# Block sums as dense rows, x added in PSUM, gamma spread later, fewer warming products: a change to an eight-core block attention and GRU kernel

## The chip, the cores and the metric

The kernel runs on the 8 cores of one Trainium2 chip. The time is device microseconds of the slowest core, from start to end of one execution. The program is the same on all cores; cores 0, 2, 4 and 6 each take one of the four batch rows, and the four odd cores run it on zeros.

## What is computed

For each batch row, `x` is [512, 512] in f32 (T rows, D columns). Two layers follow each other, each with a residual:

```python
# layer 0, seen by one batch row
block_repr = x.reshape(8, 64, 512).sum(axis=1)
keys = block_repr @ Wk.T
keys = keys / sqrt(mean(keys**2) + 1e-6) * rms_weight
attn = softmax(keys @ cond[1])                      # over the 8 blocks
proj = (attn @ block_repr) @ Wo.T                   # one row, same for all of x
y = x + proj
x1 = x + (y - mean(y)) / sqrt(var(y) + 1e-6) * ln_gamma + ln_beta
# layer 1: a GRU over the 512 rows of x1, hidden size 512, start state cond[b]
out = x1 + gru(x1)
```

The GRU is solved for all 512 steps at once by sweeps over the whole sequence (an input sweep, five coarse, one mid, four fine, one final), each of 8 items: 4 chunks of 128 hidden units by 2 segments of 256 steps.

## The kernel before, in words

`cond_resid_gru` writes the stream of each engine by hand, with a semaphore for each kind of result. All matrices are tiled by 128 partitions: `x_sb` holds x as N = 4 tiles of 128x512, a block of 64 rows being half a tile; Wk, Wo, W_ih and W_hh are held as C = 4 chunks. PSUM is eight banks of 128x512 f32, `p_rn[0..2]` and `p_z[0..4]`; `p_x` names two of them for layer 0 (`p_x[0]` is `p_z[3]`, `p_x[1]` is `p_z[2]`).

The queue of SyncE (SP) loads the four x tiles (L268), Wk (L269), Wo (L270), W_ih (L272) and W_hh (L274), in this order. ScalarE's queue loads the small rows (beta, gamma, q, the rms weight, the start state, the biases; L337 to L343).

Layer 0 on TensorE (PE), from L671 on, in the order of its stream:
- 14 warming products (L677: 128x256 f16 on a blank tile, to `p_rn[0]`, read by nobody).
- Block sums (L681 to L688): for each x tile and each of 4 column classes, 128 columns of x as the stationary operand against `sel`, [128, 2], which picks the halves. This gives the block sums already transposed, 32 columns of `p_x[0]`. A warming product stands behind each but those of the last tile. VectorE copies them to `brT` (L482).
- beta and gamma are spread over 128 partitions by products of one row (L691, L692). VectorE adds beta to x for the later residual, `xb` (L488); ScalarE copies gamma (L349). Then 8 warming products.
- Keys (L697): `brT` against Wk, 4 chunks accumulated in `p_x[1]`. An f32 product shows in the trace as two records.
- Values (L704): `brT` against Wo, in `p_z[1]`. Meanwhile ScalarE squares the keys (L351) and takes the root, and VectorE dots them with q times the rms weight (L493) and makes the scores (`score_b`, L502).
- The score product (L710) behind the values, 8 warming products, the softmax on VectorE and ScalarE (L505 to L511), the transpose of the exponentials (L714), a warming product, and the projection (L719) of the values by the exponentials, 8 rows deep, one product, to `p_x[1]`. Then 44 warming products.
- VectorE makes y for each tile, projection times the reciprocal of the exponentials' sum plus x, from `p_x[1]` (L526), takes moments with bn_stats and bn_aggr (L532, L535), and normalises in two steps (L544 subtracts the mean and multiplies by gamma, L549 scales by 1/std and adds `xb`, giving x1). The order is sums 0 and 1, moments 0 and 1, sum 2, normalising 0 and 1, sum 3, moments 2 and 3, normalising 2 and 3.
- PE turns each x1 tile (L727, four transposes), with 5 warming products behind each of the first two, and ScalarE copies it to `x1T` (L363). The tiles 2 and 3 are turned behind the first item of the input sweep.

The input sweep (L774) starts when x1 tiles 0 and 1 are in `x1T` and W_ih has landed. Coarse and fine sweeps (L804) and the mid sweep follow. PE's stream there, the other engines' orders (written by `steps`, which interleaves their parts by fixed lags) and the check of convergence at the end are not in the change, but for the number `consts` waits for.

Of the kernel before, what the change touches and what calls it, by code (L numbers as in the profile page):

```python
# [20 lines left out]
P = 128  # L21
ALU = mybir.AluOpType
# [8 lines left out]
SUM_BLOCKS = 8  # L31
# [9 lines left out]
WARM = (14, 8, 8, 1, 44, 28)  # L41
# [6 lines left out]
def cond_resid_gru(nc, x, h0, q, rms_w, wkT, woT, ln_g, ln_b, w_ih, w_hh, b_ih, b_hh, out):  # L48
    T, D = x.shape
# [10 lines left out]
    with ExitStack() as ctx:  # L60
# [29 lines left out]
        sel = sb("sel", [P, PER])  # L90
# [24 lines left out]
        gi = sb("gi", [P, C, GATES, T])  # L115

# [19 lines left out]
        def halves(t):  # L136
# [19 lines left out]
        turn_banks = [p_z[3], p_z[4], p_z[3], p_z[2]]  # L156
        out_banks = [p_z[1], p_z[2], p_rn[0], p_rn[1]]

        (wk_in, wo_in, wih_in, whh_in, rows_in, norm_in, bias_in, id_zero, id_made, consts, q_made, beta_wide, gamma_wide, br_done,
         br_ready, keys_done, key_sq, key_dot, key_rms, key_inv, score_made, score_wide, score_out, score_sb,  # L160
         top_made, low_made, exp_made, den_inv, exp_turned, exp_ready, values_done, values_out, proj_done, xb_ready, whh_diff_ready, steps_far, far_ready, far_within,
         y_ready, stats_ready, mv_ready, std_ready, rstd_ready, xg_ready, x1_ready, x1_turned, x1T_ready, starts,
# [5 lines left out]
            "wk_in wo_in wih_in whh_in rows_in norm_in bias_in id_zero id_made consts q_made beta_wide gamma_wide "  # L168
            "br_done br_ready keys_done key_sq key_dot key_rms key_inv score_made score_wide score_out score_sb "
            "top_made low_made exp_made den_inv exp_turned exp_ready values_done values_out proj_done xb_ready "  # L170
            "whh_diff_ready steps_far far_ready far_within y_ready stats_ready mv_ready std_ready rstd_ready "
            "xg_ready x1_ready x1_turned x1T_ready starts brz_ready whh16_ready whh_low_ready at_mid_ready "
            "rn_done z_done z_ready seeded grz_ready r_ready gi16_ready base_high_ready base_low_ready "
            "ident16_made rhn_ready base_n_ready npre_ready n_ready add_ready h_ready d_ready moved_ready "
            "sq_ready still_ready still_sum still_read flag_ready out_turned out_ready out_stored warm_ready "
            "r_products r_grz r_rz r_rhn r_npre r_n r_add r_new r_moved r_sq r_still r_h r_sum r_read r_turned "
            "r_out r_stored").split()]
# [84 lines left out]
        with nc.Block() as block:  # L262
# [73 lines left out]
            def _(act):  # L336
# [11 lines left out]
                act.wait_ge(gamma_wide, 1)  # L348
                act.copy(gamma_b[:], p_z[1][:]).then_inc(norm_in, 16)  # L349
# [9 lines left out]
                act.copy(values[:], p_z[1][0:SUM_BLOCKS, :]).then_inc(values_out, 1)  # L359

# [107 lines left out]
            def _(dve):  # L468
                dve.memset(blank[:], 0.0).then_inc(warm_ready, 1)  # L469
                dve.memset(eps_col[:], EPS).then_inc(consts, 1)  # L470
                dve.memset(sel[0:P // 2, 0:1], 1.0).then_inc(consts, 1)
                dve.memset(sel[P // 2:P, 0:1], 0.0).then_inc(consts, 1)
                dve.memset(sel[0:P // 2, 1:2], 0.0).then_inc(consts, 1)
                dve.memset(sel[P // 2:P, 1:2], 1.0).then_inc(consts, 1)
# [26 lines left out]
                dve.wait_ge(consts, 7)  # L501
# [9 lines left out]
                dve.reciprocal(softs[:, 2:3], softs[:, 1:2]).then_inc(den_inv, 1)  # L511
                dve.wait_ge(exp_turned, 1)
                dve.tensor_copy(exp_rows[:], p_x[0][0:SUM_BLOCKS, 128:128 + P]).then_inc(exp_ready, 1)
# [9 lines left out]
                dve.wait_ge(proj_done, 1)  # L523
                dve.wait_ge(den_inv, 1)
# [12 lines left out]
                def normed(n):  # L537
# [5 lines left out]
                    for m in (n, n + 1):  # L543
                        dve.scalar_tensor_tensor(out=y[:, m, :], in0=y[:, m, :], scalar=mv[:, m, 0:1], in1=gamma_b[:],  # L544
                                                 op0=ALU.subtract, op1=ALU.mult).then_inc(xg_ready, 1)
# [6 lines left out]
                summed(0)  # L552
                summed(1)
                moments(0)
                summed(2)
                normed(0)
                summed(3)
# [113 lines left out]
            def _(pe):  # L671
# [9 lines left out]
                pe.wait_ge(consts, 7)  # L681
# [10 lines left out]
                pe.matmul(p_z[1][:], ones_row[0:1, :], norm_rows[:, 1, :], start=True, stop=True).then_inc(gamma_wide, 1)  # L692
# [9 lines left out]
                pe.wait_ge(norm_in, 48)  # L702
                for c in range(C):
# [18 lines left out]
                def turn_x1(n):  # L722
                    pe.wait_ge(x1_ready, n + 1)
                    if n >= 2:
                        pe.wait_ge(x1T_ready, n - 1)
# [251 lines left out]
```

## Time and profile before

| what | us |
|---|---|
| median of 3 runs | 251.04 |
| lowest to highest | 250.91 to 251.79 |
| the profiled execution's own time | 250.81 |
| its span, slowest core | 249.1 |
| TensorE busy | 239.3 (96%) |
| VectorE busy | 187.6 (75%) |
| ScalarE busy | 171.1 (69%) |
| GpSimd busy | 117.6 (47%) |
| TensorE in the chain that ended last | 61% |

The span runs from the first to the last instruction of a core; the execution's own time is 1.7 us more. TensorE's busy share counts warming products too. "PE" is TensorE's products and "PEld" its loads of stationary operands. A row of the timeline merges neighbouring records of the same line.

### The profile page before, as it was taken

The numbers are of one execution on the slowest core, as the hardware profiler recorded it, in microseconds if no ns is written. First come the engines' busy times: TensorE is split into PE (matmuls) and PEld (weight loads), VectorE is DVE, ScalarE is ACT, GpSimd is POOL, SyncE is SP. The second block draws the span as 40 slices with busy tenths as digits, with TensorE's granted clock in tenths as the row PEclk, the third lists the DMA queues.
The fourth block names the chain that finished last, engine by engine and source line by source line (L and its number), as shares of the span: only waits on it lengthen the run. The fifth ranks groups of instructions, "written<-read, shape, count | busy, mean of one in ns | idle before, by whom it ended". The sixth has DMA issues, their size and how long they took to land.

```text
span 249.1 us, 5353 instructions; the slowest of 8 cores (247.9 to 249.1 us)
## 1 busy us (share of the span) xinstructions
PE 239.3 (96%) x1800; PEld 196.5 (79%) x1800; DVE 187.6 (75%) x409; ACT 171.1 (69%) x502; POOL 117.6 (47%) x170
## 2 busy tenths in 40 slices
PE   8999999999999999999999999987999999999992
PEld 7931478888888888888888888875888888888781
DVE  1141597245767899999999989878888888888885
ACT  2003322464886987777778758896988888888982
POOL 1000000222232444444444419998777767777971
PEclk9657999999999999999999999999999999999998
DMA  6999910000000000000000000000000000000013
GB/s 146 294 321 351 341 74 0 3 0 0 1 3 0 0 3 0 5 1 0 3 3 0 1 3 1 3 0 0 4 1 3 0 4 1 0 3 3 0 43 128
DMA packets 3087, 10.87 MB, mean 44 GB/s; under 512 B 738, under 2 KB 738, under 8 KB 2804
## 3 DMA queue, kind: packets, MB, share of 16 engines
q1 hardware_dynamic: 2592, 10.49, 12.9%
q8 instruction: 14, 0.23, 0.4%
q10 hardware_dynamic: 468, 0.05, 0.2%
q14 instruction: 13, 0.11, 0.1%
HBM read 9.49 MB, written 1.05 MB: 42 GB/s over the span
## 4 chain that ended last, share of the span: by engine, by line
PE 61%; DVE 13%; ACT 5%; issue 4%; POOL 3%; ACTq 0%; POOLq 0%; DVEq 0%
PE p_rn L804 24%; PE p_z L804 11%; PE p_rn L774 11%; PE p_z L774 6%; PE p_rn L795 3%; PE p_rn L793 3%; DVE p_rn L593 2%; DVE p_rn L602 2%; DVE h L624 2%; PE p_rn L786 1%; PE p_z L786 1%; ACT y L387 1%; DVE wih_sb L578 1%; POOL d L316 1%; DVE xb L647 1%
## 5 line engine op out<-in xcount | busy, mean ns | idle before, releaser
L306 POOL TENSOR_TENSOR add<-wo_sb,x_sb 128x256 f32<-128x256 f32 x96 | 69.9, 729 | 69.7 <-ACT x_sb L422 50.1
L804 PE MATMUL p_rn<-d,whh 128*128 128x256 f16 x320 | 56.0, 273 | 2.9 <-POOL d L316 2.8
L804 PE MATMUL p_rn<-h,whh 128*128 128x256 f16 x320 | 54.8, 273 | 0.0
L422 ACT ACTIVATE x_sb<-p_rn 128x256 f32<-128x256 f32 x96 | 36.8, 383 | 12.3 <-DVE p_rn L590 4.4
L804 PE MATMUL p_z<-d,whh 128*128 128x256 f16 x160 | 43.6, 272 | 0.0
L804 PE MATMUL p_z<-h,whh 128*128 128x256 f16 x160 | 43.6, 272 | 0.0
L391 ACT ACTIVATE wk_sb<-p_rn 128x256 f32<-128x256 f32 x80 | 30.8, 385 | 14.8 <-PE p_rn L804 14.4
L602 DVE TENSOR_TENSOR p_rn<-p_rn,gi 128x256 f32<-128x256 f32 x88 | 38.0, 431 | 2.8
L804 PEld LDWEIGHTS p_rn<-d,whh 128*128 128x128 f16 x320 | 29.5, 98 | 11.5 <-POOL d L316 8.2
L624 DVE TENSOR_TENSOR_SCAN h<-p_z,h,add 128x256 f16<-128x256 f32 x48 | 35.8, 746 | 0.1
L804 PEld LDWEIGHTS p_rn<-h,whh 128*128 128x128 f16 x320 | 31.0, 98 | 4.2 <-DVE h L624 0.4
L404 ACT ACTIVATE p_z<-p_z 128x256 f32<-128x256 f32 x80 | 31.8, 398 | 0.0
L624 DVE TENSOR_TENSOR_SCAN h_cur<-p_z,h_cur,add 128x256 f32<-128x256 f32 x40 | 29.7, 742 | 2.0 <-POOL add L306 2.0
L290 POOL CAST gi_sb<-gi 128x512 f16<-128x512 f32 x8 | 4.9, 611 | 55.3 <-DVE gi L569 55.3
L403 ACT ACTIVATE wo_sb<-p_z 128x256 f32<-128x256 f32 x80 | 30.8, 385 | 0.0
L774 PE MATMUL p_rn<-x1T,wih_sb 128*128 128x256 f32 x128 | 29.0, 380 | 0.2 <-issue 0.2
L316 POOL TENSOR_TENSOR d<-h_cur,h 128x256 f16<-128x256 f32 x40 | 27.1, 676 | 0.7 <-DVE h_cur L624 0.4
L774 PEld LDWEIGHTS p_rn<-x1T,wih_sb 128*128 128x128 f32 x128 | 24.2, 190 | 3.6 <-issue 0.4
L596 DVE TENSOR_TENSOR p_rn<-p_rn,wk_sb 128x256 f32<-128x256 f32 x40 | 17.2, 431 | 9.8 <-ACT wk_sb L391 9.6
L593 DVE SCALAR_TENSOR_TENSOR p_rn<-p_rn,bhh_sb,wk_sb 128x256 f32<-128x256 f32 x48 | 22.6, 472 | 2.5 <-ACT y L387 2.2
L677 PE MATMUL p_rn<-blank 128*128 128x256 f16 x125 | 19.7, 302 | 1.1 <-DVE blank L469 1.1
L677 PEld LDWEIGHTS p_rn<-blank 128*128 128x128 f16 x125 | 15.4, 126 | 5.4 <-issue 2.3
(140 smaller groups left out, 413.3 us busy)
## 6 DMA issues: line engine op xcount, KB each, us to landing
wih_sb<-w_ih SPq DMA_DIRECT2D x4, 768.0 KB, 16.1
whh_sb<-w_hh SPq DMA_DIRECT2D x4, 768.0 KB, 22.1
x_sb<-x SPq DMA_DIRECT2D x4, 256.0 KB, 4.8
wk_sb<-wkT SPq DMA_DIRECT2D x1, 1024.0 KB, 10.8
wo_sb<-woT SPq DMA_DIRECT2D x1, 1024.0 KB, 13.2
out<-xb SPq DMA_DIRECT2D x4, 256.0 KB, 2.1
norm_rows<-ln_b ACTq DMA_DIRECT2D x1, 2.0 KB
norm_rows<-ln_g ACTq DMA_DIRECT2D x1, 2.0 KB
```

Source lines behind the costliest of these rows:

```text
L306: pool.tensor_tensor(add[:, i % SLOTS, :], zc[:, i % SLOTS, :], nt[:, i % SLOTS, :], ALU.mult).then_inc(add_ready, 1)
L316: pool.tensor_tensor(d16[(i // ITEMS + 1) % 2][:, chunk(i), cols], states_out(i)[:, chunk(i), cols], at_mid[:, chunk(i), cols], ALU.subtra ...
L391: act.activation(rs[:, i % SLOTS, :], products_r(i), ACT.Sigmoid).then_inc(r_ready, 1)
L403: act.activation(zc[:, i % SLOTS, :], pre, ACT.Sigmoid, scale=-1.0)
L404: act.activation(update(i), pre, ACT.Sigmoid).then_inc(z_ready, 1)
L422: act.activation(nt[:, i % SLOTS, :], products_n(i), ACT.Tanh).then_inc(n_ready, 1)
L593: dve.scalar_tensor_tensor(out=products_n(i), in0=products_n(i), scalar=b_n, in1=r, op0=ALU.add, op1=ALU.mult).then_inc(rhn_ready, 1)
L602: dve.tensor_tensor(products_n(i), products_n(i), gi[:, chunk(i), GATE_N, seg(i)], ALU.add).then_inc(npre_ready, 1)
L624: dve.tensor_tensor_scan(states[:, chunk(i), s.start + 1:s.stop + 1], update(i), add[:, i % SLOTS, :], states[:, chunk(i), s.start:s.start ...
L677: pe.matmul(place[:, 0:L], blank[:, 0:P], blank[:], start=True, stop=True)
L774: last = pe.matmul(places[g], wih_sb[:, h, columns(g)], x1T[:, h, s], start=(h == 0 and g != GATE_N), stop=(h == C - 1), skip_group_check= ...
L804: last = pe.matmul(places[g], whh16[:, h, columns(g)], states_of(i, h)[:, h, s], start=False, stop=(n == C - 1), skip_group_check=True)
```

## The change

Seven edits, all in layer 0.

1. `sel` becomes [128, 4, 8], with a one for each tile in the two columns of its blocks (a memset of all and eight small ones, in place of four). The block sums are four products, one for a tile, with `sel[:, n, :]` stationary and the whole tile of 512 columns moving, accumulated as 8 rows in `p_x[1]`. ScalarE copies the rows to `block_rows`, a part of `gi`, and PE turns them by four transposes of 8x128 into `p_x[0]`.
2. x is added by PE: for each tile a product of x by the identity, and on top of it the projection, in a bank of the tile's own (`y_banks`). The products of tiles 0 and 1 by the identity stand in the front stage, those of 2 and 3 ahead of their projections. VectorE's four sums L526 go.
3. bn_stats and the first normalising step read the PSUM bank.
4. The reciprocal of the exponentials' sum is multiplied into `exp_rows` when they are copied.
5. The score product stands ahead of the last Wo chunk, in place of behind it.
6. gamma's product stands behind the Wo product, to `y_banks[2]`, and ScalarE's copy of it behind the copy of the values.
7. The warming products: 14 at the start as before; none among the block sums; 4 in place of 8 ahead of the keys; none in place of 8 behind the score product; 2 in place of 1 ahead of the projection; none in place of 44 behind it; 3 in place of 5 behind a turn; 28 near the end as before.

```diff
-WARM = (14, 8, 8, 1, 44, 28)
+WARM = (14, 4, 2, 3, 28)
...
-        sel = sb("sel", [P, PER])
+        sel = sb("sel", [P, N, SUM_BLOCKS])
+        block_rows = gi[0:SUM_BLOCKS, 0, 0, :]
+        y_banks = [p_rn[1], p_rn[2], p_z[4], p_z[2]]
-        turn_banks = [p_z[3], p_z[4], p_z[3], p_z[2]]
+        turn_banks = [p_z[3], p_rn[1], p_z[3], p_rn[2]]
...
-                act.wait_ge(gamma_wide, 1)
-                act.copy(gamma_b[:], p_z[1][:]).then_inc(norm_in, 16)
+                act.wait_ge(rows_done, 1)
+                act.copy(block_rows[:], p_x[1][0:SUM_BLOCKS, :]).then_inc(rows_out, 1)
...
                 act.copy(values[:], p_z[1][0:SUM_BLOCKS, :]).then_inc(values_out, 1)
+                act.wait_ge(gamma_wide, 1)
+                act.copy(gamma_b[:], y_banks[2][:]).then_inc(norm_in, 16)
...
-                dve.memset(sel[0:P // 2, 0:1], 1.0).then_inc(consts, 1)
...
+                dve.memset(sel[:], 0.0).then_inc(consts, 1)
+                dve.wait_ge(consts, 2)
+                for n in range(N):
+                    dve.memset(sel[0:P // 2, n, PER * n:PER * n + 1], 1.0).then_inc(sel_made, 1)
+                    dve.memset(sel[P // 2:P, n, PER * n + 1:PER * n + 2], 1.0).then_inc(sel_made, 1)
...
-                dve.tensor_copy(exp_rows[:], p_x[0][0:SUM_BLOCKS, 128:128 + P]).then_inc(exp_ready, 1)
+                dve.tensor_scalar(exp_rows[:], p_x[0][0:SUM_BLOCKS, 128:128 + P], softs[0:SUM_BLOCKS, 2:3], None,
+                                  ALU.mult).then_inc(exp_ready, 1)
...
-                def summed(n):
-                    dve.scalar_tensor_tensor(out=y[:, n, :], in0=p_x[1][:], scalar=softs[:, 2:3], in1=x_sb[:, n, :],
-                                             op0=ALU.mult, op1=ALU.add).then_inc(y_ready, 1)
...
-                        dve.wait_ge(y_ready, m + 1)
-                        dve.bn_stats(stats[:, m, :], y[:, m, :]).then_inc(stats_ready, 1)
+                        dve.wait_ge(proj_done, m + 1)
+                        dve.bn_stats(stats[:, m, :], y_banks[m][:]).then_inc(stats_ready, 1)
...
-                        dve.scalar_tensor_tensor(out=y[:, m, :], in0=y[:, m, :], scalar=mv[:, m, 0:1], in1=gamma_b[:],
+                        dve.scalar_tensor_tensor(out=y[:, m, :], in0=y_banks[m][:], scalar=mv[:, m, 0:1],
...
                 for n in range(N):
                     pe.wait_ge(x_in[n], 16)
-                    for c in range(C):
-                        col = c * SUM_BLOCKS + n * PER
-                        last = pe.matmul(p_x[0][:, col:col + PER], x_sb[:, n, c:D:C], sel[:], start=True, stop=True)
-                        if n < N - 1:
-                            warm(1)
+                    last = pe.matmul(p_x[1][0:SUM_BLOCKS, :], sel[:, n, :], x_sb[:, n, :], start=(n == 0),
+                                     stop=(n == N - 1))
+                last.then_inc(rows_done, 1)
+                pe.wait_ge(id_made, 1)
+                pe.matmul(y_banks[0][:], ident[:], x_sb[:, 0, :], start=True, stop=False)
+                pe.wait_ge(rows_out, 1)
+                for c in range(C):
+                    last = pe.transpose(p_x[0][:, c * SUM_BLOCKS:c * SUM_BLOCKS + SUM_BLOCKS], block_rows[:, c:D:C],
+                                        ident[0:SUM_BLOCKS, 0:SUM_BLOCKS])
                 last.then_inc(br_done, 1)
                 pe.wait_ge(norm_in, 32)
                 pe.matmul(p_z[0][:], ones_row[0:1, :], norm_rows[:, 0, :], start=True, stop=True).then_inc(beta_wide, 1)
-                pe.matmul(p_z[1][:], ones_row[0:1, :], norm_rows[:, 1, :], start=True, stop=True).then_inc(gamma_wide, 1)
+                pe.matmul(y_banks[1][:], ident[:], x_sb[:, 1, :], start=True, stop=False)
                 warm(WARM[1])
...
                 for c in range(C):
+                    if c == C - 1:
+                        pe.wait_ge(score_wide, 1)
+                        pe.matmul(p_x[0][:, 64:64 + SUM_BLOCKS], score_b[:], ident[0:SUM_BLOCKS, 0:SUM_BLOCKS],
+                                  start=True, stop=True).then_inc(score_out, 1)
                     last = pe.matmul(p_z[1][0:SUM_BLOCKS, :], brT[:, c, :], wo_sb[:, c, :], start=(c == 0),
                                      stop=(c == C - 1))
                 last.then_inc(values_done, 1)
...
+                pe.matmul(y_banks[2][:], ones_row[0:1, :], norm_rows[:, 1, :], start=True, stop=True
+                          ).then_inc(gamma_wide, 1)
                 pe.wait_ge(exp_made, 1)
                 pe.transpose(p_x[0][0:SUM_BLOCKS, 128:128 + P], soft[:, 2, :], ident[:]).then_inc(exp_turned, 1)
-                warm(WARM[3])
+                warm(WARM[2])
                 pe.wait_ge(values_out, 1)
                 pe.wait_ge(exp_ready, 1)
-                pe.wait_ge(key_dot, 1)
-                pe.matmul(p_x[1][:], exp_rows[:], values[:], start=True, stop=True).then_inc(proj_done, 1)
-                warm(WARM[4])
+                for n in range(N):
+                    if n == 2:
+                        pe.wait_ge(norm_in, 48)
+                    if n == 3:
+                        pe.wait_ge(key_sq, 1)
+                        pe.wait_ge(key_dot, 1)
+                    if n >= 2:
+                        pe.matmul(y_banks[n][:], ident[:], x_sb[:, n, :], start=True, stop=False)
+                    pe.matmul(y_banks[n][:], exp_rows[:], values[:], start=False, stop=True).then_inc(proj_done, 1)
...
                     turn_x1(n)
-                    warm(5)
+                    warm(WARM[3])
```

## Rows read from the trace of the kernel before

**Rows 1.** The cores of the profiled execution: span, mean granted TensorE clock.

```profile
core 0: 248.5 us, clock 1.000
...
core 7: 249.1 us, clock 0.968
```

**Rows 2.** The chain that ended last, core 7: start us, length us, what.

```profile
35.32 0.76 DVE x L549
...
36.13 0.66 PE p_z L727 x4
...
37.50 3.69 PE p_rn L774 x16
```

**Rows 3.** Timeline of core 7, front stage, TensorE: start us, length us, what.

```profile
10.03 1.87 PE L686 MATMUL p_z<-sel,x_sb 128*128 128x2 f32 x8
...
11.82 2.07 PE L691 MATMUL p_z<-norm_rows,ones_row 1*128 1x512 f32 x2
...
13.69 1.91 PE L692 MATMUL p_z<-norm_rows,ones_row 1*128 1x512 f32 x2
...
15.54 1.89 PE L677 MATMUL p_rn<-blank 128*128 128x256 f16 x8
...
17.35 5.58 PE L697 MATMUL p_z<-wk_sb,brT 128*8 128x512 f32 x8
```

**Rows 4.** Windows of core 7: busy us by engine, granted clock (PEclk), DMA.

```profile
6.00:8.00 2.00, 2.00 (x14) 2.00 (x13) 0.00 (x0) 0.00 (x0) 0.00 (x0) 0.93 0.97 259
8.00:10.00 2.00, 2.00 (x14) 2.00 (x13) 0.00 (x0) 0.00 (x0) 0.00 (x0) 0.50 0.96 342
...
14.00:16.00 2.00, 2.00 (x5) 0.37 (x5) 2.00 (x4) 0.30 (x1) 0.00 (x0) 0.50 1.02 357
...
34.00:36.00 2.00, 1.63 (x13) 1.01 (x11) 1.91 (x4) 0.59 (x1) 0.00 (x0) 1.00 0.00 0
```

**Rows 5.** Timeline of core 7, from the Wo product to the normalising.

```profile
22.77 3.60 PE L704 MATMUL p_z<-wo_sb,brT 128*8 128x512 f32 x8
...
22.97 0.59 ACT L351 ACTIVATE add<-p_z 8x512 f32<-8x512 f32 x1 [6.68 <-PE p_z L697]
...
24.77 0.27 DVE L502 TENSOR_SCALAR score_b<-ones_row,small 8x128 f32<-8x128 f32 x1
...
26.30 0.38 PE L710 MATMUL p_z<-ident,score_b 8*128 8x8 f32 x2
...
27.73 0.27 PE L714 MATMUL p_z<-ident,soft 128*8 128x128 f32 x1
...
28.42 1.09 PE L719 MATMUL p_z<-values,exp_rows 8*128 8x512 f32 x2 [0.31 <-ACT values L359]
...
29.45 4.98 PE L677 MATMUL p_rn<-blank 128*128 128x256 f16 x44
29.55 1.41 DVE L526 SCALAR_TENSOR_TENSOR y<-p_z,softs,x_sb 128x512 f32<-128x512 f32 x2 [0.72 <-PE p_z L719]
30.88 1.27 DVE L532 BATCH_NORM_STATS2 stats<-y 128x6 f32<-128x512 f32 x2
...
32.99 0.73 DVE L544 SCALAR_TENSOR_TENSOR y<-y,mv,gamma_b 128x512 f32<-128x512 f32 x1
```

**Rows 6.** Core 0, the loads of x (L268), Wk (L269), Wo (L270).

```profile
L268 SPq DMA_DIRECT2D x_sb<-x x4: 390/426/432, 0.7 to 2.1; - x4
...
DMA to landing us min/median/max: 2.7/5.1/7.9
...
DMA to landing us min/median/max: 11.8/11.8/11.8
...
DMA to landing us min/median/max: 14.5/14.5/14.5
```

**Rows 7.** Core 4, the loads of W_ih: issues and us to landing.

```profile
L272 SPq DMA_DIRECT2D wih_sb<-w_ih x4: 447/691/847, 3.6 to 5.5; - x4
...
DMA to landing us min/median/max: 14.7/16.9/20.1
```

More of the change, by code:

```diff
@@ L155, in cond_resid_gru @@
         p_x = [p_z[3], p_z[2]]
-        turn_banks = [p_z[3], p_z[4], p_z[3], p_z[2]]
+        y_banks = [p_rn[1], p_rn[2], p_z[4], p_z[2]]
+        turn_banks = [p_z[3], p_rn[1], p_z[3], p_rn[2]]
         out_banks = [p_z[1], p_z[2], p_rn[0], p_rn[1]]
-        (wk_in, wo_in, wih_in, whh_in, rows_in, norm_in, bias_in, id_zero, id_made, consts, q_made, beta_wide, gamma_wide, br_done,
+        (wk_in, wo_in, wih_in, whh_in, rows_in, norm_in, bias_in, id_zero, id_made, consts, sel_made, q_made, beta_wide, gamma_wide, rows_done, rows_out, br_done,
          br_ready, keys_done, key_sq, key_dot, key_rms, key_inv, score_made, score_wide, score_out, score_sb,
          top_made, low_made, exp_made, den_inv, exp_turned, exp_ready, values_done, values_out, proj_done, xb_ready, whh_diff_ready, steps_far, far_ready, far_within,
-         y_ready, stats_ready, mv_ready, std_ready, rstd_ready, xg_ready, x1_ready, x1_turned, x1T_ready, starts,
+         stats_ready, mv_ready, std_ready, rstd_ready, xg_ready, x1_ready, x1_turned, x1T_ready, starts,
          brz_ready, whh16_ready, whh_low_ready, at_mid_ready, rn_done, z_done, z_ready, seeded, grz_ready, r_ready, gi16_ready,
@@ L167, in cond_resid_gru @@
          r_moved, r_sq, r_still, r_h, r_sum, r_read, r_turned, r_out, r_stored) = [sem(n) for n in (
[L168 to L177, printed above, removed]
+            "wk_in wo_in wih_in whh_in rows_in norm_in bias_in id_zero id_made consts sel_made q_made beta_wide gamma_wide "
+            "rows_done rows_out br_done br_ready keys_done key_sq key_dot key_rms key_inv score_made score_wide "
+            "score_out score_sb top_made low_made exp_made den_inv exp_turned exp_ready values_done values_out "
+            "proj_done xb_ready whh_diff_ready steps_far far_ready far_within stats_ready mv_ready std_ready "
+            "rstd_ready xg_ready x1_ready x1_turned x1T_ready starts brz_ready whh16_ready whh_low_ready "
+            "at_mid_ready rn_done z_done z_ready seeded grz_ready r_ready gi16_ready base_high_ready "
+            "base_low_ready ident16_made rhn_ready base_n_ready npre_ready n_ready add_ready h_ready d_ready "
+            "moved_ready sq_ready still_ready still_sum still_read flag_ready out_turned out_ready out_stored "
+            "warm_ready r_products r_grz r_rz r_rhn r_npre r_n r_add r_new r_moved r_sq r_still r_h r_sum r_read "
+            "r_turned r_out r_stored").split()]
         x_in = [sem(f"x_in{n}") for n in range(N)]
@@ L500, in _ @@
                 dve.wait_ge(score_made, 1)
-                dve.wait_ge(consts, 7)
+                dve.wait_ge(consts, 4)
                 dve.tensor_scalar(score_b[:], ones_row[:], small[:, 4:5], None, ALU.mult).then_inc(score_wide, 1)
@@ L511, in _ @@
                 dve.reciprocal(softs[:, 2:3], softs[:, 1:2]).then_inc(den_inv, 1)
+                dve.wait_ge(den_inv, 1)
                 dve.wait_ge(exp_turned, 1)
[L513 removed]
+                dve.tensor_scalar(exp_rows[:], p_x[0][0:SUM_BLOCKS, 128:128 + P], softs[0:SUM_BLOCKS, 2:3], None,
+                                  ALU.mult).then_inc(exp_ready, 1)
                 dve.wait_ge(bias_in, 48)
@@ L706, in _ @@
                 last.then_inc(values_done, 1)
-                pe.wait_ge(id_made, 1)
-                pe.wait_ge(score_wide, 1)
-                pe.matmul(p_x[0][:, 64:64 + SUM_BLOCKS], score_b[:], ident[0:SUM_BLOCKS, 0:SUM_BLOCKS], start=True,
-                          stop=True).then_inc(score_out, 1)
-                warm(WARM[2])
+                pe.matmul(y_banks[2][:], ones_row[0:1, :], norm_rows[:, 1, :], start=True, stop=True
+                          ).then_inc(gamma_wide, 1)
                 pe.wait_ge(exp_made, 1)
                 pe.transpose(p_x[0][0:SUM_BLOCKS, 128:128 + P], soft[:, 2, :], ident[:]).then_inc(exp_turned, 1)
-                warm(WARM[3])
+                warm(WARM[2])
                 pe.wait_ge(values_out, 1)
                 pe.wait_ge(exp_ready, 1)
-                pe.wait_ge(key_dot, 1)
-                pe.matmul(p_x[1][:], exp_rows[:], values[:], start=True, stop=True).then_inc(proj_done, 1)
-                warm(WARM[4])
+                for n in range(N):
[7 more added lines that the diff above has]
+                    pe.matmul(y_banks[n][:], exp_rows[:], values[:], start=False, stop=True).then_inc(proj_done, 1)
                 def turn_x1(n):
                     pe.wait_ge(x1_ready, n + 1)
-                    if n >= 2:
+                    if n == 2:
                         pe.wait_ge(x1T_ready, n - 1)
@@ L819, in _ @@
                     if n == N // SEGS:
-                        warm(WARM[5], p_rn[0])
+                        warm(WARM[4], p_rn[0])
                     if n % 2 == 0:
@@ L828, in _ @@
                 pe.wait_ge(still_ready, ITEMS)
-                pe.wait_ge(consts, 7)
+                pe.wait_ge(consts, 4)
                 pe.wait_ge(far_within, 1)
```

15 lines of the change are left out of this document (3 added, 12 removed).

## The prediction, made before the changed kernel was run

> **What bounds the kernel now.** I read the cores' spans first: all eight lie within about a microsecond of each other, the slowest at 249.1 us [rows 1]. Then the chain that ended last. From 37.50 us TensorE (PE) is in it without a gap: the input sweep's first item starts there, right behind the turn of the second x1 tile at 36.13, which waited for the x1 tile that VectorE wrote from 35.32 [rows 2]. The rest of the kernel hangs rigidly on that start: 249.1 - 37.50 = 211.6 us, and the change touches nothing in it. So one quantity decides, the moment P at which the first input product starts, on whichever core is last.
>
> Ahead of P lie two stages. In the front one PE forms the block sums in products of two columns, each followed by a warming product. The last eight records start at 10.03 and end at 11.90; beta and gamma are then spread (2.07 and 1.91 us), eight warming products take 1.89, and the keys start at 17.35 [rows 3]. Most of this runs at the low clock: the granted clock of core 7 was 0.93 in 6 to 8 us and 0.50 (1.2 GHz of 2.4) in 8 to 10 and 14 to 16 us [rows 4]. The durations say it too: eight dense f32 records took 5.58 us for the keys and 3.60 us for the values that follow [rows 3, 5], and a warming product 1.89/8 = 0.24 us early against 4.98/44 = 0.11 us late. Core 0 reports a mean clock of 1.000 [rows 1], yet its span is only 0.6 us shorter, so I don't take its record as a sign that its front stage was fast.
>
> In the second stage, measured from the end of the keys (E = 22.93 on core 7, 17.35 + 5.58), P comes 14.57 us later.
>
> **The front stage after the change.** The sixteen two-column sums with their warming go; each x tile now gets one dense f32 product of 512 columns with eight outputs, two records, 0.43 us each at the full clock (3.60/8, [rows 5]) and 0.86 at the low one. They are shorter than the gaps between arrivals, so the last x tile sets the end. This differs by core, and the late core counts: on core 0 the fourth x tile was issued at 2.1 and took up to 7.9 us, landing at 10.0; Wk and Wo, issued 0.5 and 1.0 behind that tile (each issue takes some 0.43), landed at 2.6 + 11.8 = 14.4 and 3.1 + 14.5 = 17.6 [rows 6]. Before, PE was busy until 11.9 and the keys until 17.35 anyway, which hid these landings.
>
> At the full clock on core 0: row sums 10.0 to 11.0 (0.86 and the pipeline); ScalarE copies the 8x512 rows out meanwhile, 0.59 by the nearest row, the Square of the same size [rows 5]; PE does x0 times identity until 11.85, which covers that copy. Four transposes of 8x128 are not in the trace. Nearest above is the turn of a 128x128 tile, four in 0.66 [rows 2]; nearest below is the single transpose of the exponentials, 0.27 [rows 5]; I take 0.66 as the same count, to 12.5. The brT copy on VectorE (under 0.3 with its waits) is hidden by beta's product (0.86), x1 times identity (0.86) and four warming products (0.45), which carry PE from 12.5 to 14.65. Wk is there at 14.4. Keys start at 14.65 and E is 3.6 later: 18.25, 4.7 before core 7's 22.93. A core with core 7's data would start keys near 12.5, so a core with early data is not the one that ends last. The nine memsets for the selector are in VectorE's first microseconds, before any x tile has landed; they cost nothing unless x comes a microsecond or more sooner. The xb sums and wq wait on VectorE as before, in the time of the keys.
>
> **The second stage after the change**, in core 7's old times. The score product goes ahead of the last Wo chunk. Its operand is ready at 24.77 + 0.27 = 25.04, PE arrived only at 26.30 [rows 5]; two records less in front bring it to 25.44, a gain of 0.86. But the last Wo chunk (0.86) and the new gamma product (0.86) now stand between it and the transpose, which before came 1.43 behind the score: PE is free at about 27.5, while the exponentials would be ready at 26.87. So 0.63 is given back and the transpose moves from 27.73 to 27.5: gain 0.2. Normalising the exponentials in their copy costs nothing: the reciprocal is long done and it is one pass over 8x128 as before. ScalarE's values copy now precedes gamma's, about 0.6 us more on its queue; both end before 28.1, when the projection starts, and its Sqrt table load is covered by the moments.
>
> Then each tile gets its own projection (two records, 0.86) upon x times identity. The first is done when the old one was, less 0.2: VectorE starts at 29.35 instead of 29.55. The two y sums (1.41 for both, [rows 5]) leave the path; the moments of tile 0 start at once, those of tile 1 when its projection is done at 30.2, 0.2 later than VectorE could. From the first bn_stats (30.88) to the first normalising step (32.99) was 2.11 [rows 5]; now that step comes at 29.35 + 2.11 + 0.2 = 31.66, a gain of 1.3 so far, and from there to the end of L549 at 36.08 it stays 3.1. Reading a PSUM bank in bn_stats and L544 isn't shown; VectorE's two PSUM reads in L526 took 1.41 against 1.27 for two bn_stats from SBUF [rows 5], different operations, so I take 0 and keep 0.1 each, 0.4, as the bound. The Trainium skill, Perfetto Trace Analysis, section Optimizing Scalar/DVE Operations, gives about 60 ns of access for SBUF and 125 for PSUM; by that the four reads on the path would cost 0.26 us, an estimate from the page.
>
> Six more dense products on PE (28.2 to 33.4) end about when the first x1 tile is ready, 33.4, so the first turn is 0 to 0.1 late; the second tile's turn and copy are as before. P - E = 14.57 - 1.3 = 13.3. The old 44 warming products (4.98 us) ran beside VectorE [rows 5] and cost nothing, and so taking them away gains nothing. W_ih isn't late: even on core 4 it landed by 5.5 + 20.1 = 25.6 [rows 7].
>
> **Sum.** P = 18.25 + 13.3 = 31.55 on the late core; with 211.6 the span is 243.15. The profiled execution took 250.81 beside 249.1, 1.7 more: 244.9. That execution is 0.23 under the median of 251.04, so the forecast is 245.1, if the clock holds.
>
> **Rivals.** *A, forecast, chance 0.55.* The clock is at 2.4 GHz from the row sums on. For: they are dense, and PE stayed at 1.00 through the half-empty 34 to 36 us [rows 4], with a turn and five warming products per 1.5 us. Against: one-row and eight-row products. *A', chance 0.06*: the same with luckier landings, a microsecond sooner on the last core: 244.1.
>
> *B, the clock falls at the projections, chance 0.24.* Beta and gamma are products of one row, and with eight warming products behind them the granted clock stayed at 0.50 over their four dense microseconds [rows 3, 4]. After the change the stretch from the last Wo chunk to the projections holds a one-row product, a transpose, two warming products and eight-row projections; before it held nine warming products, and 44 followed. If PE drops there, four dense products cost 3.4 more (4 x 0.86), two turns with three warming products each about 1.3 more, less the 0.8 by which the second turn had waited for VectorE, and the input products pay what the keys paid until the clock was back, 5.58 - 3.60 = 2.0. That is 5.9: 251.0 on the late core, 249.9 on one with data a microsecond sooner; I take 250.3. The Trainium skill, TensorE: Matmul & The Clock Gate, Part 1, says that the default state is throttled and activity releases the throttle. By that rule this rival is what removing the warming invites; the early rows agree with it, and no row shows eight-row products alone.
>
> *C, the front stage stays slow, chance 0.06.* On the late core at 1.2 GHz: sums to 11.8, x0 to 13.5, transposes 14.5, beta (1.91) 16.4, x1 18.1, four warming products 19.0, keys 5.6: E = 24.6, P = 37.9, 251.5. The dense sums then don't do what they are for.
>
> *D, slower, chance 0.09.* B and C by one mechanism: PE isn't back at 2.4 GHz until the input sweep, since its activity between is too thin. P = 37.9 + 5.9 = 43.8 on the late core, 257; if only the keys recover, about 253. It turns to a loss as soon as the clock costs more than 5.9 us in the two stages together (37.5 - 31.6). For: nearly all the warming goes (71 of 125 products by the diff's constants and loops). Against: the keys did bring the clock back.
>
> **How the numbers follow.** Runs of this kernel tell about 0.5% (1.25 us) from no change. Faster: A, A' and a third of B, 0.70. Same: most of B and C, 0.19. Slower: D, the late edge of B and C, 0.11. The range: low 243.6, between A' and data a little sooner yet; high 251.0, B on the late core; what lies outside is D, part of C and some unseen gain. A alone would be 243.9 to 246.2: landings by 1 us, transposes 0.27 to 0.66, PSUM reads up to 0.4.
>
> **What would show it.** Right: the first L774 row at 30 to 32 us instead of 37.50; the keys' product at 12.5 to 15 and differing between cores with their landings; eight records of it in 3.6 us; granted clock 1.00 from 8 us on; the gap from the keys' end to the first input product 13.3; VectorE's first bn_stats directly behind the first projection. Wrong: keys' records of 0.86, or 512-column records of 0.86 after the Wo products (B), or a tail other than 211.6 us behind P.

## The result and the profile after

The changed kernel takes 252.15 us (median of 13 runs, 251.06 to 254.82) against 251.17 us before (13 runs): ratio 1.0035, 95% interval 1.0018 to 1.0052, a little slower. The forecast was 245.1 us, within 243.6 to 251.0. (The chip has a second, slower state that some executions fall into; ratios and their intervals use the executions outside it, so they are not exactly the quotients of the medians printed beside them.)

The timeline of core 6, the slowest of the profiled execution, shows where it went:

```profile
8.21 1.88 PE L682 MATMUL p_z<-x_sb,sel 128*8 128x512 f32 x4 [0.80 <-DMA x_sb<-x]
...
14.10 3.60 PE L699 MATMUL p_z<-wk_sb,brT 128*8 128x512 f32 x8
...
20.52 1.02 PE L709 MATMUL p_z<-wo_sb,brT 128*8 128x512 f32 x2
...
22.53 0.27 PE L715 MATMUL p_z<-ident,soft 128*8 128x128 f32 x1
...
23.40 3.15 PE L727 MATMUL p_rn<-values,exp_rows 8*128 8x512 f32 x4 [0.38 <-DVE exp_rows L519]
...
24.87 0.70 DVE L533 BATCH_NORM_STATS2 stats<-p_rn 128x6 f32<-128x512 f32 x1 [1.12 <-PE p_rn L727]
...
26.47 2.08 PE L726 MATMUL p_z<-x_sb,ident 128*128 128x512 f32 x2
...
28.48 2.07 PE L727 MATMUL p_z<-values,exp_rows 8*128 8x512 f32 x2
...
28.79 0.75 DVE L550 SCALAR_TENSOR_TENSOR x<-y,std,xb 128x512 f32<-128x512 f32 x1
...
30.48 2.08 PE L726 MATMUL p_z<-x_sb,ident 128*128 128x512 f32 x2
...
32.48 2.07 PE L727 MATMUL p_z<-values,exp_rows 8*128 8x512 f32 x2
...
34.49 1.11 PE L734 MATMUL p_z<-ident,x 128*128 128x128 f32 x4
...
37.82 3.69 PE L781 MATMUL p_rn<-x1T,wih_sb 128*128 128x256 f32 x16
```

The front stage does what was forecast. Here the last x tile held TensorE up for 0.80 us, the keys started at 14.10 (17.35 in [rows 3]), and their eight records took 3.60 us in place of 5.58. They end at 17.70 where they had ended at 22.93: 5.2 us gained. On the other cores they start at 12.83 to 14.60.

Behind the first projection all of it is lost. Four records of L727, two products, take 3.15 us, and from then on each two-record product takes 2.07, where its like (L709) had taken 1.02 just before, pipeline's end included. VectorE has the first x1 tile ready at 29.54 (28.79 + 0.75), but in TensorE's stream the products of tiles 2 and 3 stand ahead of its turn, which starts only at 34.49, and the first input product starts at 37.82 (37.50 in [rows 2]). So four of the six slow products hold up tiles that don't need them. The windows of the same core give the granted clock (the first number behind POOL's; the columns are those of [rows 4]):

```profile
22.00:24.00 2.00, 1.62 (x7) 0.59 (x6) 0.84 (x8) 1.45 (x3) 0.00 (x0) 1.00 0.96 332
24.00:26.00 2.00, 2.00 (x4) 0.45 (x2) 0.70 (x1) 0.58 (x1) 0.00 (x0) 0.50 1.07 341
...
34.00:36.00 2.00, 2.00 (x8) 1.33 (x8) 0.91 (x3) 0.36 (x1) 0.00 (x0) 0.50 0.04 18
36.00:38.00 2.00, 1.92 (x10) 1.34 (x9) 0.06 (x1) 1.07 (x4) 0.00 (x0) 0.58 0.00 0
38.00:40.00 2.00, 2.00 (x10) 1.77 (x10) 1.91 (x4) 1.21 (x1) 0.00 (x0) 1.00 0.00 0
```

It falls to 0.50 (1.2 GHz) while the 8-row projections run and is back at 38. All eight cores show this fall in their records' durations. Only its time differs, and with it the span:

```profile
core 1: 246.6 us, clock 0.979
...
core 6: 249.5 us, clock 0.972
```

On core 1 (core 6) the first input product came at 34.88 (37.82), 18.45 (20.12) behind the keys; over the eight cores it was 17.5 to 20.3. Behind P the rest took 211.7 us on core 6 (249.5 - 37.82), as before. It was up to 212.7 on cores whose first input products still ran at the low clock: on core 0 its first sixteen records took 4.60 us where core 1's took 3.69.

### The profile page after: what moved, and what is told of

Its sections match the earlier page's. It is cut to its first block, busy times and chain, and to the rows that moved or that the text cites. A ratio compares the mean times of both kernels' runs of the same rounds, so it can differ in the third digit from the quotient of the medians.

```text
span 249.5 us, 5199 instructions; the slowest of 8 cores (246.6 to 249.5 us)
## 1 busy us (share of the span) xinstructions
PE 239.5 (96%) x1723; PEld 187.3 (75%) x1723; DVE 185.8 (74%) x410; ACT 171.7 (69%) x503; POOL 117.4 (47%) x170
## 3 DMA queue, kind: packets, MB, share of 16 engines
HBM read 9.49 MB, written 1.05 MB: 42 GB/s over the span
## 4 chain that ended last, share of the span: by engine, by line
PE 72%; DVE 13%; ACT 5%; issue 4%; POOL 3%; DMA 3%; SPq 0%; ACTq 0%; POOLq 0%; DVEq 0%
PE p_rn L811 24%; PE p_z L811 11%; PE p_rn L781 11%; PE p_z L781 6%; PE p_rn L800 3%; PE p_rn L802 3%; DMA x_sb<-x 3%; DVE p_rn L590 2%; DVE p_rn L599 2%; DVE h L621 2%; PE p_z L726 2%; PE p_z L727 2%; PE p_rn L793 1%; PE p_z L793 1%; PE p_z L699 1%
## 5 line engine op out<-in xcount | busy, mean ns | idle before, releaser
L802 PE MATMUL p_rn<-wih_sb,ident 128*128 128x256 f16 x80 | 19.6, 273 | 0.0
L800 PE MATMUL p_rn<-wih_sb,ident 128*128 128x256 f16 x80 | 19.6, 273 | 0.0
## 6 DMA issues: line engine op xcount, KB each, us to landing
whh_sb<-w_hh SPq DMA_DIRECT2D x4, 768.0 KB, 23.1
```

What stands on the lines that cost most here:

```text
L800: pe.matmul(places[g], ident16[:], base_high[:, c, KEPT[g], s], start=(g != GATE_N), stop=False, skip_group_check=True)
L802: pe.matmul(places[g], ident16[:], base_low[:, c, KEPT[g], s], start=False, stop=False, skip_group_check=True)
```

## The experiments

My theory T after this result: TensorE loses its clock because most of its products between the Wo product and the turns are only 1 or 8 rows deep. (The depth of a product is the number of rows, or partitions, that it sums over: the first number of `8*128` in a row of the profile.) The main rival U: it loses it because it idles there, or has too few products of any kind. "Held" below counts the cores, of eight in the profiled execution, on which the projection records stayed at full rate throughout. For the other executions only each core's span and mean clock are on record; in them a core counts as having kept the clock if its mean is 0.994 or more. P - E is the time from the end of the keys to the first input product. Each median stands beside that of the kernel before on the same chip.

**1. Deeper projections.** The real rows stay 8; the operands get zeros below them, written by GpSimd at the start:

```diff
-        exp_rows = sb("exp_rows", [SUM_BLOCKS, P])
-        values = sb("values", [SUM_BLOCKS, D])
+        exp_rows = sb("exp_rows", [128, P])
+        values = sb("values", [128, D])
...
+                pool.memset(values[:], 0.0).then_inc(deep_made, 1)
+                pool.memset(exp_rows[:], 0.0).then_inc(deep_made, 1)
```

with a wait for `deep_made` ahead of both copies into rows 0 to 7.

> The changed kernel with one difference: the projections are products of 128 rows, 8 real and 120 of zeros, in place of 8 rows. Their count, their columns and so their time on TensorE at a given clock are the same. Theory T (TensorE lost the clock because its products there are only 8 and 1 rows deep): the granted clock stays at 1.00 from 22 us on, projection and identity records take 0.43 us in place of 1.0, the first input product comes 13.3 us behind the keys in place of 20.1, and the time is 244.5 to 245.5 us. Rival U (it was lost because TensorE idles, or because too few products of any kind are left between the Wo product and the turns): depth changes nothing, the clock falls at 23 to 24 us, 252 us.

245.2 us against 251.08, ratio 0.9763 (0.9740 to 0.9786). Held on all eight. The timeline of core 3, its slowest:

```profile
22.96 1.96 PE L732 MATMUL p_rn<-values,exp_rows 128*128 128x512 f32 x4 [0.36 <-DVE exp_rows L524]
...
24.10 0.70 DVE L538 BATCH_NORM_STATS2 stats<-p_rn 128x6 f32<-128x512 f32 x1 [0.77 <-PE p_rn L732]
...
24.76 1.02 PE L731 MATMUL p_z<-x_sb,ident 128*128 128x512 f32 x2
...
25.19 0.19 PEld L732 LDWEIGHTS p_z<-values,exp_rows 128*128 128x128 f32 x1 [0.24 <-issue]
...
25.61 1.02 PE L732 MATMUL p_z<-values,exp_rows 128*128 128x512 f32 x2
...
26.47 1.02 PE L731 MATMUL p_z<-x_sb,ident 128*128 128x512 f32 x2
...
27.33 1.02 PE L732 MATMUL p_z<-values,exp_rows 128*128 128x512 f32 x2
...
29.34 1.29 DVE L538 BATCH_NORM_STATS2 stats<-p_z 128x6 f32<-128x512 f32 x2
...
30.86 3.69 PE L786 MATMUL p_rn<-x1T,wih_sb 128*128 128x256 f32 x16 [0.39 <-issue]
```

Its windows, where the changed kernel's had gone to 0.50:

```profile
22.00:24.00 2.00, 1.64 (x7) 0.79 (x7) 0.85 (x8) 1.71 (x2) 0.00 (x0) 1.00 0.98 292
24.00:26.00 2.00, 2.00 (x6) 0.85 (x5) 1.61 (x4) 0.25 (x2) 0.00 (x0) 1.00 0.99 341
```

The products are the same in number and columns as in the changed kernel; each now takes 1.02 us with its pipeline's end, in place of 2.07, and starts 0.86 behind the one before. P - E is 13.58 on all cores. TensorE idles in this stretch as before (0.36 us ahead of the first projection). T stands, and U falls for this stretch: 120 rows of zeros are worth 7 us. (That idling costs the clock too, where there is more of it, shows in experiment 4.)

**2. The dose.** The same edit with 32 and with 64 rows.

> As e1_deep, but the projections are 32 rows deep (8 real, 24 of zeros) in place of 128. If what counts is whether a product reaches beyond the first rows at all, or how many groups of 32 rows it uses: one group, as with 8 rows, so the clock falls as in the changed kernel, 252 us. If it counts rows in proportion, 32 of 128 is a quarter of e1_deep's share: between the two, falling on some cores and not on others, 248 to 252 us. If anything above 8 rows is enough: 245 us.

> e1_deep with 64 rows in place of 128. With 32 rows one core of eight kept the clock, with 128 all. If rows count in proportion: most cores keep it, the slowest of eight may not, 245 to 250 us. If only the full depth counts: 251 to 252 us, as with 32.

| rows of the projections | median us (before) | ratio, interval | held | kept, all executions | P - E where held |
|---|---|---|---|---|---|
| 8, the change | 252.15 (251.17) | 1.0035 (1.0018 to 1.0052) | 0 of 8 | 0 of 104 | |
| 32 | 251.56 (251.26) | 1.0019 (0.9999 to 1.0039) | 1 | 26 of 80 | 13.91 |
| 64 | 251.44 (251.18) | 1.0020 (0.9999 to 1.0042) | 6 | 52 of 96 | 13.91, one 14.49 behind a late Wo |
| 128 | 245.2 (251.08) | 0.9763 (0.9740 to 0.9786) | 8 | 38 of 40 | 13.58 |

The profiled execution with 64 rows was the fastest of its twelve, so its 6 of 8 flatters; over all of them about half the cores kept the clock, and a third with 32 rows. With 8, 32 and 64 rows the two kinds of core lie well apart: those that kept it have spans up to 244.3 us, the others 246.5 and more. The two cores of the 128-row runs that fell short of 0.994 had 0.988 and spans of 243.4 and 243.9, a short loss.

Three cores of the run with 64 rows:

```profile
core 0: 243.1 us, clock 0.998
core 1: 248.2 us, clock 0.972
...
core 5: 248.4 us, clock 0.967
```

In these runs depth works by degrees, in how many cores keep the clock. The time doesn't: it is that of the slowest of eight, so six cores that keep the clock win nothing.

**3. Warming products instead.** 24 of them given back, `warm(8)` ahead of the transpose and `warm(4)` behind each 8-row projection.

> The changed kernel with 24 warming products given back: 8 ahead of the transpose of the exponentials and 4 behind each of the four projections, which stay 8 rows deep. At the full clock these cost TensorE 24 x 0.113 = 2.7 us, of which about 1.7 us is on the path. Theory T: dense 128-row products are in the stretch again, the clock holds, first input product 15 us behind the keys, 246.5 to 247.5 us. If 24 of them aren't enough and the clock falls anyway: 253 to 255 us, the warming now paid at the low clock.

253.02 us against 251.08, ratio 1.0044 (1.0014 to 1.0074). T had expected the clock to hold, and that missed. In the profiled execution two cores kept it (245.6 and 245.9 us) and on six it fell, between 24 and 28 us; those pay the warming at the low clock as well, up to 251.2. Over all ten executions 41 of 80 cores kept it, where none of 104 had without the warming. So the warming helps, about as often as 64 rows did, but it is the dearer remedy: on the two cores that held, P - E was 16.64 and 16.81, some 2.8 us more than with 32 or 64 rows, so that all of its 2.7 us stood in the path and not the 1.7 I had expected.

**4. The kernel before without its warming** there: `WARM = (14, 8, 0, 1, 0, 28)`.

> The kernel before without the 8 warming products behind the score product and the 44 behind the projection, nothing else changed. My prediction said that the 44 ran beside VectorE and that taking them away costs nothing: then 251 us. Theory T: TensorE has nothing to do for 5 us beside VectorE's moments and loses the clock; turns and the first input product run at 1.2 GHz, 0.6 + 2.0 us: 253 to 254 us, granted clock 0.50 at some point between 30 and 38 us.

251.71 us against 251.08, ratio 1.0033 (1.0023 to 1.0043): slower. That is less than T said, and more than the nothing of the prediction. The windows of core 0 and its TensorE:

```profile
30.00:32.00 2.00, 0.00 (x0) 0.00 (x0) 2.00 (x6) 0.00 (x0) 0.00 (x0) 0.78 0.77 286
32.00:34.00 2.00, 0.00 (x0) 0.00 (x0) 1.91 (x5) 0.30 (x1) 0.00 (x0) 0.50 0.29 113
...
38.00:40.00 2.00, 2.00 (x11) 1.75 (x10) 1.71 (x4) 1.45 (x2) 0.00 (x0) 1.00 0.00 0
```

```profile
28.12 1.09 PE L719 MATMUL p_z<-values,exp_rows 8*128 8x512 f32 x2 [0.31 <-ACT values L359]
34.32 1.11 PE L727 MATMUL p_z<-ident,x 128*128 128x128 f32 x4 [5.11 <-DVE x L549]
...
38.09 3.68 PE L774 MATMUL p_rn<-x1T,wih_sb 128*128 128x256 f32 x16
```

TensorE sits idle for 5.11 us, the clock falls to 0.50 (on all eight cores) and on core 0 is back when the first input product starts, having cost the two turns 0.9 us (P - E 15.46 against 14.57). In the kernel before, the fall comes where little depends on it; in the changed one it comes ahead of four to six products in the path.

**5. The halves apart.** The front part alone in the kernel before (7 warming products in the place of x0 times identity):

> The kernel before with the front part of the change alone: block sums as four dense products, copied and turned (7 warming products where the change has x0 times identity); gamma, softmax, one projection, 44 warming products and VectorE's sums stay as before. My prediction's front stage: keys start at 14 to 15 us in place of 17.35 and end 3.6 later; the old second stage of 14.6 us with the clock held then gives the first input product at 33 us in place of 37.5 and 246 to 247 us. If the gain of the front is not passed on (another wait, for Wo or the small loads, takes its place): above 249 us.

247.05 us against 251.08, ratio 0.9831 (0.9815 to 0.9846), P - E 14.57 on all cores. Four of them lost the clock in this front, so that the keys took up to 5.30 us; the change's own front, with two 128-row identity products there in place of warming and of gamma's one row, didn't. That fits T, but the one-row products weren't varied alone. The profiled execution is the slowest of its five. This row is from core 6:

```profile
14.72 5.30 PE L707 MATMUL p_z<-wk_sb,brT 128*8 128x512 f32 x8
```

The rest alone, on the old front, with 8 and with 128 rows:

> The changed kernel with the front part undone: block sums as sixteen two-column products with their warming, brT copied at once, 8 warming products ahead of the keys; both early identity products, the later gamma, the score product's place and the four 8-row projections as changed. The front then ends at about 23 to 24 us (x0 and x1 times identity are 3.4 us at the low clock in place of gamma's 1.9, but they are 128 rows deep and may bring the clock back sooner). Theory T: the clock falls at the projections, first input product 17.5 to 20.3 us after the keys, 254 to 257 us, so this half of the change alone is a clear loss and the front half (247.0 us alone) hides it. Rival: the halves only lose together, 250 to 251 us.

> As e6_tail with projections of 128 rows. Theory T: the second stage is 13.6 us as in e1_deep in place of 14.6 before, the keys end at 23 to 24 us: 250 to 251.5 us, and 4 to 6 us less than e6_tail. Rival U: no difference to e6_tail.

257.97 us against 251.26 with 8 rows, ratio 1.0270 (1.0248 to 1.0293): P - E 18.7 to 19.9 and keys that end at 23.1 to 24.8, since the two identity products run in the slow front. That is 1 us above the 254 to 257 expected. 251.34 with 128 rows, ratio 1.0008 (0.9996 to 1.0020), P - E 13.58, and 6.6 us less than with 8 (4 to 6 expected). So the front half alone was worth 4.0 us, the other half alone cost 6.7, and the change as a whole hid the one in the other. The two don't simply add up (2.7 us of loss, where the change lost 1.0): one reason is that on the new front the two identity products run at the full clock, 1.13 us each in place of 2.06.

**6. gamma's place,** on e1_deep. First its product behind the second projection, in the warming products' bank:

```diff
-                pe.matmul(y_banks[2][:], ones_row[0:1, :], norm_rows[:, 1, :], start=True, stop=True
-                          ).then_inc(gamma_wide, 1)
...
                     if n == 2:
-                        pe.wait_ge(norm_in, 48)
+                        pe.matmul(p_rn[0][:], ones_row[0:1, :], norm_rows[:, 1, :], start=True, stop=True
+                                  ).then_inc(gamma_wide, 1)
...
                     turn_x1(n)
+                    if n == 0:
+                        pe.wait_ge(norm_in, 48)
```

The wait for gamma's copy moves behind the first turn, since the warming products there are the next to write that bank.

> e1_deep with gamma's product moved from ahead of the transpose of the exponentials to behind the second projection, in the bank of the warming products. My reading: in e1_deep the exponentials wait 0.6 us for that product. The transpose then comes 0.6 us earlier, the first projection too, and TensorE's seven products there end when the first x1 tile is ready: first input product 12.9 to 13.1 us behind the keys in place of 13.58, 0.5 us less than e1_deep, 244.6 us. If gamma's copy (0.6 us) is now late for the first normalising step: no gain, 245.2 us.

246.66 us against 251.26, ratio 0.9822 (0.9806 to 0.9837), worse than e1_deep; P - E 14.75. Core 6 shows why:

```profile
24.98 0.30 DVE L541 BATCH_NORM_AGGREGATE mv<-stats 128x2 f32<-128x6 f32 x2
...
25.46 0.59 ACT L367 COPY gamma_b<-p_rn 128x512 f32<-128x512 f32 x1 [3.44 <-PE p_rn L724]
...
26.07 1.28 ACT L376 ACT_TABLE_LOAD   x1
...
27.36 0.29 ACT L376 ACTIVATE std<-mv,eps_col 128x2 f32<-128x2 f32 x1
...
27.79 0.75 DVE L550 SCALAR_TENSOR_TENSOR y<-p_rn,mv,gamma_b 128x512 f32<-128x512 f32 x1
```

I had looked for gamma's copy being late for the normalising step. By itself that would have cost some 0.3 us: the copy ends at 26.05, and the step could have started 0.46 behind the moments, as in e1_deep, at 25.74. But ScalarE has it and the Sqrt table load ahead of the root: the moments are done at 25.28, the copy takes ScalarE until 26.05 and the load, which the moments had hidden before, until 27.35. The root starts 2.1 us behind the moments, against almost at once in e1_deep; 0.9 of that had been gained by the earlier projection. One of the six executions took 251.16 us, with core 6 at a mean clock of 0.979 and a span of 249.5: with gamma's one-row product between the projections even 128 rows didn't always keep the clock. Then directly behind the transpose, where the two warming products stood:

> e1_deep with gamma's product directly behind the transpose of the exponentials, in the place of the two warming products there, and ScalarE's order unchanged. In e8_gamma the transpose did come 0.6 us earlier, but gamma's copy came late, and with it ScalarE's Sqrt table load, 1.28 us, which then stood in the path. Here gamma's product fills TensorE's idle time behind the transpose and ends about 0.2 us behind the moment at which the first projection could start; the table load ends before the moments do. First projection 4.9 to 5.3 us behind the keys in place of 5.68, first input product 13.1 to 13.3 in place of 13.58, 244.9 us; with the order of e8_gamma's mistake repeated: 246.5 us.

P - E is 13.12 on seven cores, 0.46 less than in e1_deep, as expected. The time doesn't show it: 245.32 us against 251.18, ratio 0.9771 (0.9743 to 0.9798), and with five executions of each a gain of 0.46 us would not stand out. In the profiled execution core 0 was the slowest, where TensorE waited for Wo (P - E 14.25):

```profile
18.70 2.74 PE L714 MATMUL p_z<-wo_sb,brT 128*8 128x512 f32 x6 [0.97 <-DMA wo_sb<-woT]
```

**7. Without the twelve warming products left** in layer 0, projections 128 deep: `WARM = (14, 0, 0, 0, 28)`.

> e1_deep without the twelve warming products that are left between the block sums and the input sweep (4 ahead of the keys, 2 ahead of the projection, 3 behind each turn). If the depth of the projections alone holds the clock: 244.5 to 245.5 us, the keys up to 0.4 us earlier on cores whose Wk has landed. If the warming products behind the turns are needed, where TensorE waits for VectorE and ScalarE: the first input product begins at 1.2 GHz, 1.7 to 2 us more on some core, 246.5 to 247.5 us.

245.73 us against 251.18, ratio 0.9786 (0.9752 to 0.9820). Seven cores at P - E 13.57 or 13.58. On core 2 the clock fell as the projections began and came back under them, and P - E was 15.27:

```profile
23.22 3.65 PE L732 MATMUL p_rn<-values,exp_rows 128*128 128x512 f32 x4 [0.58 <-DVE exp_rows L524]
```

```profile
24.00:26.00 2.00, 2.00 (x4) 0.87 (x3) 0.70 (x1) 0.41 (x1) 0.00 (x0) 0.50 0.99 323
26.00:28.00 2.00, 2.00 (x6) 0.77 (x5) 0.92 (x3) 0.15 (x1) 0.00 (x0) 0.81 1.03 353
28.00:30.00 2.00, 2.00 (x6) 0.83 (x5) 1.73 (x4) 0.15 (x1) 0.00 (x0) 1.00 0.98 304
```

In the changed kernel the fall on core 5 came at the same point (0.78 in 22 to 24 us), and there, under 8-row projections, the clock was still at 0.50 in 34 to 36 us and P - E was 20.34. So the deep products also got the clock back here, where the shallow ones didn't. The expectation had the risk behind the turns; it showed ahead of the projections. Over all executions 25 of 32 cores kept the clock here and 38 of 40 in e1_deep, so the few warming products look like a small insurance and are not what holds the clock; the medians, four and five executions, don't separate the two.

## Why the prediction was wrong, step by step

- **Front stage: right.** Keys at 12.5 to 15 us, differing by core with the landings, eight records in 3.6 us: 12.83 to 14.60, and 3.60.
- **Second stage, had the clock held: mis-sized by a little.** The sum said 13.3; e1_deep has 13.58, and the shallower products where the clock held 13.9. Against the steps, the first projection in e1_deep's core 3 came 5.67 behind the keys where I had 5.29 (the transpose 4.82 for 4.57, and 0.34 for the copy that also normalises, 0.28 before), and everything behind it shifts by that 0.3 to 0.4. Reading PSUM cost VectorE next to nothing: bn_stats takes 0.70 us, two from SBUF had 1.27 with the overlap, two from PSUM have 1.29. The 0.26 us estimated from the Trainium skill, Perfetto Trace Analysis, section Optimizing Scalar/DVE Operations, is more than the rows show.
- **The tail: right; the sum, had the clock held, close, in part by luck.** e1_deep took 245.2 for the 245.1 forecast, with 211.5 to 211.8 us behind P on all cores of both kernels. But in its profiled execution (244.16) the slowest core ended its keys at 17.29, where I had 18.25, and took 13.57 behind them, where I had 13.3: earlier data and a longer second stage offset each other in part.
- **"Taking them away gains nothing", the warming: half of it.** They had indeed cost nothing. In the forecast I gave no price to being without them, only in rival B, and that is 0.6 us even in the kernel before (experiment 4).
- **"The clock is at 2.4 GHz from the row sums on": the step that failed.** The forecast's P - E = 13.3 took every product behind the keys at the full clock, 0.86 us for each 8-row projection and each identity product. Measured was a fall to 0.50 at the projections, 2.0 us from one such product to the next, and P - E = 17.5 to 20.3. Rival A, the clock holds, had got 0.55, rival B, it falls at the projections, 0.24, and B is what happened on all eight cores, with the sign I had named for it, slow 512-column records behind the Wo products. I let A rest on the windows in which TensorE was half empty and kept 1.00. Those windows held 128-row products. The row that bore on the question was the other one: four dense microseconds of one-row products that left the clock at 0.50. I had both, and weighed busy time where depth was what differed. The Trainium skill, TensorE: Matmul & The Clock Gate, Part 1, says that activity releases the throttle; the trace agrees (in the kernel before, the keys began at the low clock and the values behind them ran at the full one), and the dose runs show that a product's busy time alone is no measure of it.
- **B's price: near in sum, wrong in its terms.** I took 250.3, with 251.0 as the range's end, and 5.9 us for the fall. Against e1_deep's core 3, core 6 has:

| term of B | predicted us | core 6 | core 1 |
|---|---|---|---|
| first two projections | 0 | 1.3 | 0.1 |
| the four products behind them | 3.4 | 4.6 | 4.1 |
| two turns with their warming | 0.5 | 0.7 | 0.7 |
| input products, behind P | 2.0 | 0.0 | 0.1 |
| together | 5.9 | 6.6 | 5.0 |

That the sum comes near is luck: the 2.0 us for the input products came to 1.0 at most (on the cores with up to 212.7 us behind P), and the four products cost more than a doubling, since a product whose depth differs from the last one's starts later at either clock (see the last section). On core 6 the fall came already in the first two projections; I had it behind them, as on core 1. With eight cores falling at different times the time follows the worst, and in most executions some core was worse than these: the median is 252.15 where the profiled execution took 251.2.

Left open: whether the one-row gamma product and the 8-row projections each do harm, or only together; gamma stayed one row deep in every run. How the clock would behave with 8-row products and no gap at all wasn't tried. Nor was another order of the changed kernel: with the turns of tiles 0 and 1 ahead of the identity products and projections of tiles 2 and 3, up to four of the six slow products should leave the path, even at the low clock.

## What to carry to other kernels

Before removing warming products, or replacing other work by TensorE products, look at how many rows deep the products are that remain: here a busy TensorE row in the profile wasn't one that kept the clock. If a product in a thin stretch is shallow, padding its operands with zero rows cost no TensorE time here and did what 24 warming products did on half of the cores only. Run the halves of a change alone: here one half was worth 4.0 us and the other lost 6.7, and only the sum looked like a change of little effect. With several cores, count how many of them keep a state, and in more than one execution, since the slowest decides.

## What the hardware showed that I had not expected

- Zero rows count: with 120 rows of zeros below the eight real ones the projections ran at 1.00 on all eight profiled cores, where most had run at 0.50. The depth of the instruction mattered, and not its data.
- The effect is gradual over cores: 0 of 104, 26 of 80, 52 of 96 and 38 of 40 kept the clock with 8, 32, 64 and 128 rows.
- Where products of different depth alternate, each starts 0.19 us later at the same clock. With 128 rows throughout, the next product's operand is loaded (PEld) while the product before it runs, 0.42 us ahead (25.19 and 25.61 in experiment 1), and a product starts 0.86 us behind the last. With 32 rows between 128-row products the load starts together with its product, and the distance is 1.05 us, as on core 1 of the run with 32 rows:

```profile
23.91 1.12 PE L731 MATMUL p_z<-x_sb,ident 128*128 128x512 f32 x2
...
24.96 0.29 PEld L732 LDWEIGHTS p_z<-values,exp_rows 32*128 32x128 f32 x2 [0.76 <-issue]
24.96 1.12 PE L732 MATMUL p_z<-values,exp_rows 32*128 32x512 f32 x2
```

  That is the 0.3 us between P - E of 13.9 and 13.58; the rest of the four delays goes where TensorE had waited for the second x1 tile.
- A table load moves with the instruction ahead of it: behind a copy that came 2.9 us later against the keys' end its 1.28 us turned from hidden into a part of the path (experiment 6).
